# Recurrent slots: sigmoids as clamped exponentials, norm roots as Ln and Exp on ScalarE

## What was changed

It acts in the recurrent slots.

- The time mix's gate: sr becomes exp(-z) by a Relu with a bias of 22 and an Exp of its negative with the same bias, and VectorE multiplies the denominator by (1 + sr) before its Ln, in place of the product of sr and the numerator. The time mix of stream 0, layer 0 in the pairs after the first keeps its Tanh.
- The channel mix's sigmoid becomes Relu, Exp, Ln with a bias of 1 and Exp of the negative, on ScalarE, each waiting for the one before.
- The roots of the norms in the slots become Ln of the variance plus EPS and Exp with a scale of -0.5, on ScalarE, behind the slot's sigmoid. VectorE no longer adds EPS there, and GpSimd keeps the roots of the other norms.
- The table of Exp and Ln is loaded at the start and once before the decays of stream 0, layer 0, and no longer in each slot and at the start of the attention. The cap TOP on an exponent goes from 40 to 22.

```diff
@@ -35,7 +35,7 @@
 EPS = 1e-5
 RMS_EPS = 1e-6
 FAR = -1e38
-TOP = 40.0
+TOP = 22.0
 
 F32 = mybir.dt.float32
 F32R = mybir.dt.float32r
...
@@ -237,6 +252,13 @@
             steps[s] += 1
             return steps[s]
 
+        act_steps = [0, 0]
+
+        def act_done(s, ins):
+            ins.then_inc(sig["act_own"][s], 1)
+            act_steps[s] += 1
+            return act_steps[s]
+
...
@@ -329,6 +351,9 @@
             @block.vector
             def _(dve):
                 nc.vector.memset(HALF[:, :], -0.5).then_inc(setup["half"], 1)
+                nc.vector.memset(FLOOR[:, 0:1], LEAST_IN_DEN)
+                nc.vector.memset(FLOOR[:, 1:2], LEAST)
+                nc.vector.memset(EPSILON[:, :], EPS)
                 for s in range(STREAMS):
                     dve.wait_ge(sig["x_loaded"][s], 16)
                     ahead_stats(dve, s, x0)
@@ -422,10 +447,7 @@
                 for p in range(PAIRS):
 
 
-                    order = []
-                    for time_mix, channel_mix in slots(0):
-                        order += [part[0] for part in (time_mix, channel_mix) if part]
-                    seen = [0, 0]
+                    seen = [2 * LAYERS, 2 * LAYERS]
                     def root(s):
                         seen[s] += 1
                         pool.wait_ge(sig["var"][s], past("var", p) + seen[s])
@@ -434,15 +456,11 @@
 
                     def rows_out(s):
 
-                        pool.wait_ge(sig["rstd"][s], past("rstd", p + 1))
+                        pool.wait_ge(sig["rstd"][s], rooted(s, p) + 2 + ROUNDS)
                         for b in range(ROWS):
                             last = nc.gpsimd.tensor_scalar(xn[s][:, b, :], x[s][:, b, :], mvar[s][:, b, 0:1],
                                                            rstd[s][:, b:b + 1], ALU.subtract, ALU.mult)
                         last.then_inc(sig["rows_out"][s], 1)
-
-                    seen[:] = [1 if p else 0, 0]
-                    for s in order[1 if p else 0:]:
-                        root(s)
 
                     for s in both:
                         root(s)
@@ -797,7 +815,11 @@
 
             @block.scalar
             def _(act):
+                act_steps[:] = [0, 0]
                 for p in range(PAIRS):
+                    def own(s, n):
+                        act.wait_ge(sig["act_own"][s], n)
+
                     def vecs(name, l):
                         return VECS[:, VEC[name] + l:VEC[name] + l + 1]
 
@@ -837,11 +859,14 @@
                             nc.scalar.activation(sr[s][:, :], ps[s][:, 3, :], ACT.Tanh, scale=0.5).then_inc(
                                 sig["sr"][s], 1)
                         else:
-                            nc.scalar.activation(sr[s][:, :], ps[s][:, 3, :], ACT.Sigmoid).then_inc(sig["sr"][s], 1)
+                            own(s, act_done(s, nc.scalar.activation(sr[s][:, :], ps[s][:, 3, :], ACT.Relu,
+                                                                    bias=FLOOR[:, 0:1])))
+                            nc.scalar.activation(sr[s][:, :], sr[s][:, :], ACT.Exp, scale=-1.0,
+                                                 bias=FLOOR[:, 0:1]).then_inc(sig["sr"][s], 1)
 
                     def decays(p, s, l):
-                        nc.scalar.preload_act_table_set("natural_log_exp_and_others")
-
+                        if (s, l) == (0, 0):
+                            nc.scalar.preload_act_table_set("natural_log_exp_and_others")
                         act.wait_ge(sig["args"][s], past("args", p) + 3 * l + 1)
                         nc.scalar.activation(inner(cc[s]), inner(cc[s]), ACT.Exp).then_inc(sig["decays"][s], 1)
                         act.wait_ge(sig["args"][s], past("args", p) + 3 * l + 2)
@@ -853,9 +878,7 @@
 
                     def inverse_of(p, s, l):
                         act.wait_ge(sig["den"][s], past("den", p) + l + 1)
-                        nc.scalar.activation(den[s][:, :, :], den[s][:, :, :], ACT.Ln).then_inc(
-                            sig["act_own"][s], 1)
-                        act.wait_ge(sig["act_own"][s], past("act_own", p) + l + 1)
+                        own(s, act_done(s, nc.scalar.activation(den[s][:, :, :], den[s][:, :, :], ACT.Ln)))
                         nc.scalar.activation(den[s][:, :, :], den[s][:, :, :], ACT.Exp, scale=-1.0).then_inc(
                             sig["inv"][s], 1)
 
@@ -867,6 +890,19 @@
                         act.wait_ge(sig["relu"][c], past("relu", p) + FF * m + f + 1)
                         nc.scalar.activation(kf[c][:, f, :], kf[c][:, f, :], ACT.Square).then_inc(
                             sig["squared"][c], 1)
+
+                    if p == 0:
+                        nc.scalar.preload_act_table_set("natural_log_exp_and_others")
+                    roots = [1 if p else 0, 0]
+
+                    def root(s):
+
+                        roots[s] += 1
+                        act.wait_ge(sig["var"][s], past("var", p) + roots[s])
+                        own(s, act_done(s, nc.scalar.activation(veps[s][:, :], mvar[s][:, :, 1], ACT.Ln,
+                                                                bias=EPSILON[:, 0:1])))
+                        nc.scalar.activation(rstd[s][:, :], veps[s][:, :], ACT.Exp, scale=-0.5).then_inc(
+                            sig["root"][s], 1)
 
                     for time_mix, channel_mix in slots(p):
                         if time_mix:
@@ -905,7 +941,17 @@
                             square(c, m, 2)
                             square(c, m, 3)
                             act.wait_ge(sig["cr"][c], past("cr", p) + m + 1)
-                            nc.scalar.activation(sr[c][:, :], ps[c][:, 0, :], ACT.Sigmoid).then_inc(sig["sig"][c], 1)
+                            own(c, act_done(c, nc.scalar.activation(sr[c][:, :], ps[c][:, 0, :], ACT.Relu,
+                                                                    bias=FLOOR[:, 1:2])))
+                            own(c, act_done(c, nc.scalar.activation(sr[c][:, :], sr[c][:, :], ACT.Exp, scale=-1.0,
+                                                                    bias=FLOOR[:, 1:2])))
+                            own(c, act_done(c, nc.scalar.activation(sr[c][:, :], sr[c][:, :], ACT.Ln, bias=1.0)))
+                            nc.scalar.activation(sr[c][:, :], sr[c][:, :], ACT.Exp, scale=-1.0).then_inc(
+                                sig["sig"][c], 1)
+                        if time_mix:
+                            root(s)
+                        if channel_mix:
+                            root(c)
 
 
                     def exponentials(s, b):
@@ -1013,6 +1058,18 @@
                     def need(s, n):
                         dve.wait_ge(dve_own[s], n)
 
+                    def slot_stats(s):
+                        for b in range(ROWS):
+                            n = done(s, nc.vector.bn_stats(stats[s][:, b, :], x[s][:, b, :]))
+                        return n
+
+                    def slot_variances(s, n):
+
+                        need(s, n)
+                        for b in range(ROWS):
+                            last = nc.vector.bn_aggr(mvar[s][:, b, :], stats[s][:, b, :])
+                        last.then_inc(sig["var"][s], 1)
+
                     def variances(s, src, eps, rms=False):
 
                         for b in range(ROWS):
@@ -1034,7 +1091,12 @@
                     def normed(s, dst, src):
 
                         norms[s] += 1
-                        dve.wait_ge(sig["rstd"][s], past("rstd", p) + norms[s])
+                        if norms[s] > 2 * LAYERS:
+                            dve.wait_ge(sig["rstd"][s], rooted(s, p) + norms[s] - 2 * LAYERS)
+                        elif p and (s, norms[s]) == (0, 1):
+                            dve.wait_ge(sig["rstd"][s], rooted(s, p))
+                        else:
+                            dve.wait_ge(sig["root"][s], slot_rooted(s, p) + norms[s] - (1 if p and s == 0 else 0))
                         for b in range(ROWS):
                             last = nc.vector.tensor_scalar(dst[s][:, b, :], src[s][:, b, :], mvar[s][:, b, 0:1],
                                                            rstd[s][:, b:b + 1], ALU.subtract, ALU.mult)
@@ -1112,8 +1174,15 @@
                         dve.wait_ge(sig["decays"][s], past("decays", p) + 3 * l + 3)
                         done(s, nc.vector.tensor_tensor(num[s][:, :, :], zz[s], v, ALU.mult))
                         need(s, n_b)
-                        nc.vector.tensor_tensor(den[s][:, :, :], zz[s], before(sbb[s]), ALU.add).then_inc(
-                            sig["den"][s], 1)
+                        if p and (s, l) == (0, 0):
+                            nc.vector.tensor_tensor(den[s][:, :, :], zz[s], before(sbb[s]), ALU.add).then_inc(
+                                sig["den"][s], 1)
+                        else:
+                            need(s, done(s, nc.vector.tensor_tensor(den[s][:, :, :], zz[s], before(sbb[s]), ALU.add)))
```

(41 more changed lines are left out.)

## The program it belongs to

```python
def layernorm(x, w, b):
    m = jnp.mean(x, axis=-1, keepdims=True)
    v = jnp.var(x, axis=-1, keepdims=True)
    return (x - m) * lax.rsqrt(v + EPS) * w + b

x = layernorm(x, ln0_w, ln0_b)
for l in range(L):
    h = layernorm(x, ln1_w[l], ln1_b[l])
    hh = time_shift(h)
    xk = h * tmk[l] + hh * (1 - tmk[l])
    xv = h * tmv[l] + hh * (1 - tmv[l])
    xr = h * tmr[l] + hh * (1 - tmr[l])
    k = jnp.einsum('btc,oc->bto', xk, Wk[l])
    v = jnp.einsum('btc,oc->bto', xv, Wv[l])
    sr = jax.nn.sigmoid(jnp.einsum('btc,oc->bto', xr, Wr[l]))
    rwkv = sr * wkv(time_decay[l], time_first[l], k, v)     # wkv = num / den, a scan over time
    x = x + jnp.einsum('bto,co->btc', rwkv, Wo[l])
    h = layernorm(x, ln2_w[l], ln2_b[l])
    hh = time_shift(h)
    xk = h * cmk[l] + hh * (1 - cmk[l])
    xr = h * cmr[l] + hh * (1 - cmr[l])
    kf = jnp.einsum('btc,fc->btf', xk, Wck[l])
    kf = jnp.square(jax.nn.relu(kf))
    kv = jnp.einsum('btf,cf->btc', kf, Wcv[l])
    x = x + jax.nn.sigmoid(jnp.einsum('btc,oc->bto', xr, Wcr[l])) * kv
...
```

## Baseline

| | |
|---|---|
| median of 3 runs | 1512.17 us (1511.86 to 1512.79) |
| the profiled execution, its own time | 1507.21 us |
| its span in the trace | 1505.4 us |
| PE busy | 1308.0 us (87%) |
| DVE busy | 1064.4 us (71%) |
| ACT busy | 789.2 us (52%) |
| POOL busy | 222.5 us (15%) |
| chain that ended last | PE 46%, DVE 34%, ACT 11%, POOL 4%, issue 3% |
| mean granted TensorE clock | 0.976 of full speed |
| one table load of ScalarE | 1.28 us |
| table loads for the channel mix's sigmoid (L908), the time mix's (L840), and back to Exp (L843) | 28, 5 and 32 |

### One profiled run, no edit

One profiled execution on the slowest core, in us unless ns is written; L12 is line 12 of the kernel. 1 busy time (PEld: TensorE's weight loads), 2 busy tenths in 40 slices (PEclk: granted clock), 3 DMA queues, 4 the chain that ended last, 5 costly groups with the idle time before them and its releaser, 6 DMA issues.

```text
span 1505.4 us, 24878 instructions
## 1 busy us (share of the span) xinstructions
PE 1308.0 (87%) x9856; PEld 925.6 (61%) x9856; DVE 1064.4 (71%) x2882; ACT 789.2 (52%) x1179; POOL 222.5 (15%) x228
## 2 busy tenths in 40 slices
PE   0899988799889999789979999878997999887995
PEld 0667666566567676566647676655655676665663
DVE  4777775478788777558877778646778777754776
ACT  3555644455546556355636556536555556444662
POOL 3011010043120010004321010002422110100003
PEclk9999999999999999999999999999998999999997
DMA  5000000000000000000000000000000000000000
GB/s 179 0 1 1 1 8 22 2 1 1 8 22 1 1 1 22 9 2 1 1 8 22 1 1 1 29 2 1 1 8 22 1 1 1 8 9 2 1 1 15
DMA packets 13680, 15.66 MB, mean 10 GB/s; under 512 B 2158, under 2 KB 10748, under 8 KB 13436
## 3 DMA queue, kind: packets, MB, share of 16 engines
q1 hardware_dynamic: 12508, 8.82, 2.0%
q10 hardware_dynamic: 1056, 5.24, 0.9%
HBM read 11.97 MB, written 2.10 MB: 9 GB/s over the span
## 4 chain that ended last, share of the span: by engine, by line
PE 46%; DVE 34%; ACT 11%; POOL 4%; issue 3%; DVEq 0%; POOLq 0%
PE ps L488 15%; PE ps L483 11%; DVE stats L1019 4%; DVE xn L1039 4%; PE ps L493 4%; PE ps L494 4%; ACT kf L917 3%; POOL rstd L432 3%; DVE sa L1121 2%; DVE sbb L1110 2%; ACT L843 2%; PE ps L607 2%; PE ps L478 2%; DVE mvar L1022 2%; PE ps L596 2%
## 5 line engine op out<-in xcount | busy, mean ns | idle before, releaser
L432 POOL TENSOR_TENSOR rstd<-veps,HALF 128x4 f32<-128x4 f32 x96 | 106.0, 1105 | 1194.8 <-DVE veps L1031 1031.9
L806 ACT ACTIVATE hp<-ps,VECS 128x512 f32<-128x512 f32 x64 | 49.8, 778 | 265.1 <-PE ps L478 265.1
L499 PE MATMUL ps<-CONST 128*128 128x128 f32 x1440 | 175.7, 277 | 0.0
L499 PEld LDWEIGHTS ps<-CONST 128*128 128x128 f32 x1440 | 169.8, 194 | 4.4 <-issue 3.5
L488 PE MATMUL ps<-mr,WE 128*128 128x512 f32 x256 | 135.6, 612 | 0.0
L1071 DVE TENSOR_REDUCE smax<-ps 128x16 f32<-128x2048 f32 x32 | 73.3, 2289 | 87.6 <-PE ps L573 87.6
L483 PE MATMUL ps<-W,kf 128*128 128x128 f32 x1024 | 125.2, 275 | 0.0
L488 PE MATMUL ps<-mk,W 128*128 128x512 f32 x256 | 118.7, 607 | 4.5 <-DVE mk L1054 4.5
L483 PEld LDWEIGHTS ps<-W,kf 128*128 128x128 f32 x1024 | 119.5, 192 | 3.0 <-issue 3.0
L1285 DVE SCALAR_TENSOR_TENSOR x<-ps,gt,x 128x128 f32<-128x128 f32 x352 | 98.9, 343 | 16.6 <-PE ps L483 16.5
L493 PE MATMUL ps<-hp,W 128*128 128x512 f32 x192 | 105.3, 631 | 0.9 <-ACT hp L806 0.9
(11 more groups left out here) (172 smaller groups left out, 2609.5 us busy)
## 6 DMA issues: line engine op xcount, KB each, us to landing
W<-wl ACTq DMA_DIRECT2D x4, 832.0 KB, 5.5
x<-xs SPq DMA_DIRECT2D x8, 256.0 KB, 3.4
ctxs<-ctxT SPq DMA_DIRECT2D x8, 256.0 KB, 3.3
kf<-bias_rows SPq DMA_DIRECT2D x8, 256.0 KB, 2.7
out<-xn SPq DMA_DIRECT2D x8, 256.0 KB, 2.3
WE<-we ACTq DMA_DIRECT2D x1, 1536.0 KB, 9.1
ROWB<-rows SPq DMA_DIRECT2D x1, 268.0 KB, 5.6
kf<-wx ACTq DMA_DIRECT2D x1, 192.0 KB, 7.7
```

Of the source, the lines that this page charges most:

```text
L432: nc.gpsimd.tensor_tensor(rstd[s][:, :], veps[s][:, :], HALF[:, :], ALU.pow).then_inc(sig["rstd"][s], 1)
L499: nc.tensor.matmul(ps[s][:, bank, 0:P], IDENT, IDENT, start=True, stop=True)
```

## Timing with the edit

Faster: a run takes 1.1% less time than it did.

The changed kernel takes 1494.87 us (median of 4 runs, 1493.49 to 1497.63) against 1512.01 us (1508.80 to 1512.79) of the kernel before: a ratio of 0.9893 with a 95% interval of 0.9873 to 0.9913, 16 us less with 13 to 19 us in the interval (the two medians are 17 us apart). The profiled execution took 1494.93 us. One of the four executions of the first experiment's kernel was slow, with 3792 us for a cause that is not known, and is left out of its ratio.

A forecast was written before the change was run, and what follows sets the result against it. In the recurrent slots the chain was taken to run through VectorE and what it waits for. The terms -20 - 11 + 13.5 came near -18 us, with a little more from slot 1's loads: 1494 us, between 1482 and 1506.

The forecast's parts named there:

- The crossing between slots: Between slots, two ScalarE operations replace GpSimd's root: 0.7 us less, EPS step another 0.08, some 26 crossings, about -20 us.
- The wait for the first exponential: Within a slot, the cv product's 0.45 us wait behind a table load goes in about 25 slots: -11 us.
- The price of a table load: On ScalarE ahead of the first exponential, a load of 1.28 us goes and one Exp of 0.63 us comes.
- The channel mix's gate: Three operations of 0.63 us replace a load: 0.6 us more, still ending before VectorE wants it.
- Slot 8: ScalarE takes stream 1's root before the keys, delaying the first softmax exponential: +3.4 us in each of four pairs, +13.5 us.
- The strongest way to the other side: Gate chain 1 us late in every full slot, slot 8 delay doubled: gives back 28 and 13 us, about 1535 us.

The follow-up runs named there:

- the first experiment: The changed kernel with slot 8's root (stream 1, one a pair) back on GpSimd and its EPS step on VectorE; 0.978 of the kernel before, 1477 us.

## Review

### Why the prediction was right in sum, and what its terms measured

The prediction was 1494 us in a range of 1482 to 1506, and the kernel takes 1494.87. The main cause of the measured 16 us is that VectorE waits less in each recurrent slot: for the norm's root, which ScalarE makes in place of GpSimd (with the EPS step 0.96 us of the 1.27 that a full slot of 22.91 us lost), and for the first exponential, which stood behind a table load of ScalarE (0.36 us). Off this goes what one root a pair on ScalarE costs in slot 8, at the border to the attention. With the sigmoids alone changed and the roots left on GpSimd the kernel took 0.9931 of the time before (10 us less); with the roots of the slots before slot 8 on ScalarE as well it took 0.978 (another 23 us less, with some 6 us either way); with slot 8's root there too, which is the change, 0.9893 (17 us more, with some 5 either way). They are steps from one kernel to the next, so they add up to the 16 us by themselves.

- **The crossing between slots, predicted 0.7 us for each of 26 and 0.08 for an EPS step, -20 us: right, a little more in the trace.** The slots that the prediction lists are 25, which makes it 19.5. The stretch from the statistics to the normalization went from 1.31 to 0.59 us, 0.72 less. The EPS step between the two sets of statistics gave 0.24 in place of 0.08: 0.96 us a slot, 23 us in the 24 periods from slot 1 to slot 7. By the two kernels above it is 23 us, with some 6 us either way. The prediction took 0.22 us for each of the two small ScalarE operations; they take 0.30 (with the EPS as a bias from memory) and 0.21. The page "ScalarE: Activation LUTs" of the Trainium skill, under "What ACT_TABLE_LOAD costs", has each bias given as a per-partition pointer add about 93 ns to an operation. This trace agrees: the two take 297 and 205 ns, and an Exp of 512 columns takes 0.72 us with such a bias against 0.63.
- **The wait for the first exponential, predicted 0.45 us in some 25 slots, -11 us: right in its mechanism, 0.36 us in place of 0.45.** The wait went, in the slots where it was forecast; in slot 1 of the later pairs VectorE still waits 1.31 us for GpSimd. But the prediction looked at that one wait and not at the next: the inverse denominator is ready 9.05 us after the slot's first scan before and after the change, because ScalarE makes it behind squares of the channel mix, and so a new wait of 0.23 us came there. Over the 24 periods the traces give 28.6 us less, of which 5.6 are left for this term beside the 23 of the crossing. The sigmoids alone gave 10 us, 5 to 15 in the interval, which holds the predicted 11 too. That the load stood on this path is shown by the kernel with a load of 1.28 us put back in each time mix: the slot period rose from 21.65 to 22.85 us and the time by 32 us.
- **The price of a table load, taken as 1.28 us from the row: right.** With the load put back, the exponential started 0.02 us after the load's end (87.95 + 1.28 to 89.25), and VectorE's wait was 1.30 us. Before the change, at a switch from the set of Sigmoid, the Sigmoid ended at 109.27, the load ran from 109.28 for 1.28 us, and the exponential started at 110.58. The page "ScalarE: Activation LUTs" of the Trainium skill, in the same section, adds a drain of about 1.38 us to the load at each switch to a different set. This trace differs: it has 0.01 us ahead of the load and 0.02 behind it, so the measured 1.28 us stand.
- **The channel mix's gate, predicted 0.6 us longer and still early enough: right, with little to spare.** From its first operation to the end of its last it takes 2.75 us (95.17 to 97.92) against 1.89 before (117.69 to 119.58), so 0.86 us longer. VectorE's product began at 98.12, 0.20 us later, where the margin had been 1.5 us.
- **Slot 8, predicted +3.4 us in each pair, +13.5: right, 15.1 by the traces.** ScalarE's fixed order put the keys and the first softmax exponential behind the root of stream 1. Relative to the statistics the exponential came 3.14 us later than before in every pair: 12.6 us for four. Putting that one root back on GpSimd gave 17 us, with some 5 us either way, which holds both 12.6 and 13.5. In the traces the stage from slot 7 to the last exponential is 17.9 us longer than before, but 2.8 of these stay with that root on GpSimd again (368.4 against 365.6 us), and 2.6 in the kernel with the sigmoids alone. The other 15.1 go with the root: 12.6 of delay and some 2.5 more, which the prediction does not have. TensorE's granted clock is part of them. The row that follows is the changed kernel's, from the first exponential of the first pair to the second; the next is the same stretch before the change (columns: window, its length, busy time and instructions of PE, PEld, DVE, ACT, POOL, then the clock as a share of 2.4 GHz, DMA share, GB/s):

```profile
232.61:245.36 12.75, 9.39 (x133) 5.96 (x133) 4.80 (x5) 4.11 (x7) 0.00 (x0) 0.87 0.01 1
```

```profile
237.58:249.11 11.53, 9.65 (x145) 6.21 (x145) 8.03 (x16) 4.10 (x7) 1.27 (x1) 1.00 0.09 24
```

  The stretch is 1.22 us longer at a mean of 0.87, parts of it at the lower level of 1.2 GHz (eight small products took 0.43 us and later 0.22), than at 1.00, 2.4 GHz, and 0.8 to 0.9 us longer in the other three pairs. TensorE had stood idle for 3.72 us just ahead of the exponential's products. Whether that idle stretch was the reason stays open, and three things speak against it as the whole reason. With 2.9 of the 3.7 us filled with unused products the stretch was still 12.4, 12.4 and 12.6 us in three pairs and 11.5 in one, and the stage as long as without the fill. In the second pair of the changed kernel the lower level began only at 605.80, 10.5 us after the exponential's start. And the stretch was slow once without any such idle time, in the third pair of the kernel with slot 8's root on GpSimd, where TensorE waited 0.55 us (12.49 us; the lower level began 10.3 us after the exponential):

```profile
947.61:960.10 12.49, 10.69 (x146) 7.16 (x147) 8.69 (x16) 4.09 (x7) 1.26 (x1) 0.91 0.08 22
```

- **What cancelled.** The traces differ by 12.4 us in their spans and the medians by 17. In the changed kernel's profiled execution slot 1 of the first pair took 2.1 us longer than before, at products of twice the usual length (1.71 us for two in place of 0.86), and the stage from the attention to the next pair took 3.6 us less in the third. Part of the first does go with the change, and was not in the prediction: the five kernels of the experiments have 20.9 to 21.9 us from slot 0's scan to slot 1's, against 19.74 before, and there the load stays and now stands behind two operations of the gate (sr to the exponential cc 2.76 us, from 43.45 to 46.21, against 1.91 before). TensorE's granted clock is another part: between these two scans the mean is 0.92 in the changed kernel and 0.88 to 0.92 in the five others, with a stretch of 3.4 us at 1.2 GHz in each, and in the one trace before the change it is 1.00. Why it falls there with the change is not shown. The rest of both moved between executions.
- **The strongest way to the other side, a gate that comes 1 us late in every slot and a slot 8 delay twice as large, for 1535 us:** neither happened. The gate was 0.2 us early, and the delay with what followed was 17 us, with some 5 us either way, in place of 27.

### What to carry to other kernels

A tiny operation that a far engine does in 1 us and that the chain waits for is worth moving to an engine that does it in 0.5, but the move is paid for with that engine's fixed order: look for the one place where the new owner has independent work behind it, here four times 3.14 us for a root that nobody needed early, and leave that one where it was. When a wait is taken off a chain, look for the next input that the same engine waits for: it can cap the gain, as the inverse denominator did at 0.36 of 0.45 us. When a table load stands ahead of an operation that another engine waits for, its price is the wait and not its share of the busy time, and arithmetic put in its place costs there at once. The parts of a change should be timed apart: here the roots before slot 8, added to the sigmoids, brought 23 us, and the whole brought 16.

### What the runs showed of the hardware beyond the expectation

TensorE's granted clock was 0.95 through the first two pairs' slots of the profiled execution with slot 8's root on GpSimd, and 1.00 in its last pair, with the same instructions (columns: window, its length, busy time and instructions of PE, PEld, DVE, ACT, POOL, then the clock as a share of 2.4 GHz, DMA share, GB/s):

```profile
100.50:122.60 22.10, 21.79 (x130) 16.06 (x129) 17.45 (x43) 14.29 (x26) 0.00 (x0) 0.95 0.00 1
...
1150.00:1171.60 21.60, 21.22 (x131) 15.88 (x130) 17.41 (x43) 14.26 (x26) 0.00 (x0) 1.00 0.00 1
```

In the first, every two 512-column products took 0.90 in place of 0.86 us, and the slot period was 22.11 us against 21.65. TensorE's program is the same there as in the changed kernel, whose profiled execution ran these slots at 1.00; what set 0.95 is not shown. So the changed slot follows TensorE's clock: the wait for the inverse denominator grew from 0.23 to 0.56 us. This execution, at a mean clock of 0.953, took 1481.71 us, and two others of the same kernel, at 0.975 and 0.972, took 1474.17 and 1475.00 us.
